# A new order of the first two groups and of the end in a recommendation tower on one core

### What is the reference?

```python
# 2048 samples, 27 features, tables of 1000 to 125000 rows of 128 floats
e = jnp.stack([tbl_f[ids[:, f]] for f in range(27)], axis=1)       # (2048, 27, 128)
x = jnp.einsum('bfd,bgd->bfg', e, e)
z = x[:, TRIL_I, TRIL_J]                                           # 351 dot products
h = jnp.concatenate([z, dense_ctx], axis=1)                        # (2048, 367)
h = jnp.maximum(h @ W_top1 + b_top1, 0.0)                          # 512
h = jnp.maximum(h @ W_top2 + b_top2, 0.0)                          # 256
y = h @ W_top3
```

### What does the change do?

The opening: the first two hot fills of group 1 go into the two banks of the layers (`mlp_ps`), which are still free, and the cold fills of group 0's second tile and its pair banks 1 to 3 are interleaved with them. ScalarE instead of VectorE localises group 0's ids. VectorE waits, before each subtraction, for its earlier one-hot columns and, after it, for the subtraction itself. Layer 1 is cut into halves. The end: the last group's pairs get a home of their own in the memory of the spent ids, all cold fills of the second tile come ahead of the pair banks, layer 1 of the group before stands between and after the pair banks, the pair moves are shared out anew, and ScalarE issues none of the last transfers. `EMPTIED` numbers the fills in the order in which ScalarE empties them.

```diff
@@ order()
+        b = g - 1
         if g == 0:
-            steps += hot[:3] + cold[0] + hot[3:] + [("pairs", g, 0)] + cold[1][:2] + [("pairs", g, 1)] + cold[1][2:]
+            steps += hot[:3] + cold[0] + hot[3:] + [("pairs", g, 0)]
+            first_cold = cold[1]
+            continue
+        if b == 0:
+            steps += [hot[0]] + first_cold[:2] + [("pairs", b, 1), first_cold[2], hot[1]] + first_cold[3:]
+            steps += [("pairs", b, 2), ("pairs", b, 3)]
         else:
-            b = g - 1
-            steps += [hot[0]] + ([("layer3", b - 1)] if b > 0 else [])
-            steps += [("pairs", b, 2), hot[1], ("pairs", b, 3), hot[2]] + cold[0][:2] + [hot[3]] + cold[0][2:4]
-            steps += hot[4:] + cold[0][4:] + [("layer1", b), ("pairs", g, 0)]
-            if g < LAST:
-                steps += cold[1][:2] + [("layer2", b, 0), ("pairs", g, 1)] + cold[1][2:] + [("layer2", b, 1)]
-            else:
-                steps += cold[1][:-1] + [("pairs", g, 1), cold[1][-1], ("pairs", g, 2), ("pairs", g, 3)]
-    return steps + [("layer2", LAST - 1, 0), ("layer2", LAST - 1, 1)]
+            steps += [hot[0], ("layer3", b - 1), ("pairs", b, 2), hot[1], ("pairs", b, 3)]
+        steps += [hot[2]] + cold[0][:2] + [hot[3]] + cold[0][2:4] + hot[4:] + cold[0][4:]
+        if g < LAST:
+            steps += [("layer1", b, 0), ("layer1", b, 1), ("pairs", g, 0)] + cold[1][:2] + [("layer2", b, 0)]
+            steps += [("pairs", g, 1)] + cold[1][2:] + [("layer2", b, 1)]
+        else:
+            steps += cold[1] + [("pairs", g, 0), ("pairs", g, 1), ("layer1", b, 0), ("pairs", g, 2), ("pairs", g, 3)]
+            steps += [("layer1", b, 1), ("layer2", b, 0), ("layer2", b, 1)]
+    return steps
...
+WAITING = [step for step in FILL if step[0] == "hot" and step[1] == 1 and step[2] < 2]
...
-        shares = {"dve": (STRIPS, STRIPS, 0, STRIPS - 1), "act": (0, 0, STRIPS, 1)}
+        shares = {"dve": (3, 1, 2, 2), "act": (1, 3, 2, 2)}
...
-    movers = (("sp", "pool"), ("pool", "act", "sp", "pool", "act"))[t]
+    movers = (("sp", "pool"), ("pool", "sp"))[t]
...
+        spent_ids = hot_ids[:, :, :].rearrange("p s (h c) -> p (s h) c", c=COLS).bitcast(F32)
+        homes_of_pairs = [work[:, 0:SLOTS, :]] * LAST + [spent_ids[:, 0:SLOTS, :]]
...
+        def fill_psum(step):
+            return mlp_ps[WAITING.index(step)] if step in WAITING else fill_ps[ring_place(step) % FILL_RING]
...
@@ ScalarE
-                        elif step[1] == LAST:
-                            complete_zt(act, LAST, P, COLS, lows_by("act", 1), z_last_in[1])
...
+            def localise_ids(step):
+
+                slot = HOT_FILL[step] % IDS_RING
+                act.wait_ge(hot_ids_in[slot], 16 * (HOT_FILL[step] // IDS_RING + 1))
+                act.wait_ge(first_row_ok, 2)
+                for width, k0, k1 in runs_of(step):
+                    ids = hot_ids[:, slot, k0 * COLS:k1 * COLS]
+                    n = WIDTHS.index(width)
+                    nc.scalar.activation(ids.bitcast(F32), ids, ACT.Identity, bias=minus_first_row[:, n:n + 1]
+                                         ).then_inc(hot_ids_local, 1)
...
@@ VectorE, make_low(k)
                 dve.wait_ge(hi_made, k + 1)
+
+                wait_count(dve, hot_made, 2 * min(k, N_HOT[0]))
                 nc.vector.tensor_tensor(table_lo[:, c0:c1, :], raw_table(k), table_hi[:, c0:c1, :].bitcast(F32),
                                         ALU.subtract).then_inc(lo_made, 1)
+                dve.wait_ge(lo_made, k + 1)
...
-            localise_ids(("hot", 0, 0))
...
-                        if k == tables_of(step)[0]:
+                        if k == tables_of(step)[0] and NEXT_HOT[step][1] > 0:
                             localise_ids(NEXT_HOT[step])
...
-                    if bank == 0:
+                    if bank == 0 and g < LAST:
                         wait_count(dve, z_in, g * (16 * Z_MOVES))
+                    elif bank == 0:
+                        dve.wait_ge(hot_made, len(PARTS))
+                        nc.vector.memset(zt[LAST], 0.0).then_inc(zt_clear, 1)
+                        dve.wait_ge(zt_clear, 2)
```

More of the change, by code:

```diff
@@ L109, with is_early, emptying, ring_place @@
 BANK = numbered("pairs")
+WAITING = [step for step in FILL if step[0] == "hot" and step[1] == 1 and step[2] < 2]
 NEXT_HOT = {a: b for a, b in zip(list(HOT_FILL), list(HOT_FILL)[1:])}
+def is_early(step):
+    return step[0] == "hot" and step[1] > 0 and step[2] < 2
+def emptying():
+    found, early = [], []
+    for step in STEPS:
+        if is_early(step):
+            early.append(step)
+        elif step in FILL:
+            found.append(step)
+        elif step[0] == "pairs" and step[2] == PAIR_BANKS - 1:
+            found, early = found + early, []
+    return {step: n for n, step in enumerate(found)}
+EMPTIED = emptying()
+RING = [step for step in FILL if step not in WAITING]
+def ring_place(step):
+    return RING.index(step)
 def strips_of(engine, g, bank):
     if g == LAST:
-        shares = {"dve": (STRIPS, STRIPS, 0, STRIPS - 1), "act": (0, 0, STRIPS, 1)}
+        shares = {"dve": (3, 1, 2, 2), "act": (1, 3, 2, 2)}
     else:
@@ L259, in build @@
         first_row = sb("first_row", [P, len(WIDTHS)])
+        minus_first_row = sb("minus_first_row", [P, len(WIDTHS)])
         ident = sb("ident", [P, P])
@@ L268, in build @@
         work = sb("work", [P, max(SLOTS + K2 + M2, (RAW_SLOTS - 1) * MAX_CHUNKS * DIM // COLS), COLS])
-        pair_cols = work[:, 0:SLOTS, :]
-        low_cols, zt = work[:, 0:LOW_SLOTS, :], work[:, LOW_SLOTS:SLOTS, :]
+        spent_ids = hot_ids[:, :, :].rearrange("p s (h c) -> p (s h) c", c=COLS).bitcast(F32)
+        homes_of_pairs = [work[:, 0:SLOTS, :]] * LAST + [spent_ids[:, 0:SLOTS, :]]
+        zt = [home[:, LOW_SLOTS:SLOTS, :] for home in homes_of_pairs]
+        low_cols = [home[:, 0:LOW_SLOTS, :] for home in homes_of_pairs]
         h1, h2 = work[:, SLOTS:SLOTS + K2, :], work[:, SLOTS + K2:SLOTS + K2 + M2, :]
@@ L327, in complete_zt @@
                 if low == 0:
-                    engine.dma_start(zt[row:row + DENSE, chunk, c0:c1],
+                    engine.dma_start(zt[g][row:row + DENSE, chunk, c0:c1],
                                      dense[:, g * COLS + c0:g * COLS + c1]).then_inc(landed, 16)
@@ L331, in complete_zt @@
                     from_row, slot = STRIP * place(low)[0], place(low)[1]
-                    engine.dma_start(zt[row:row + low, chunk, c0:c1],
-                                     low_cols[from_row:from_row + low, slot, c0:c1]).then_inc(landed, 16)
+                    engine.dma_start(zt[g][row:row + low, chunk, c0:c1],
+                                     low_cols[g][from_row:from_row + low, slot, c0:c1]).then_inc(landed, 16)
         def gathered(g, t, j):
             return 16 * sum(cold_fills(i)[j][1] for i in range(g + 1) if j < len(cold_fills(i)))
+        def fill_psum(step):
+            return mlp_ps[WAITING.index(step)] if step in WAITING else fill_ps[ring_place(step) % FILL_RING]
         def mlp_psum(m):
@@ L369, in move_pairs @@
                 for q in range(STRIPS):
-                    last = copy(pair_cols[STRIP * q:STRIP * q + PAIR_COLS, place(q + 1)[1]:, at:at + BANK_ROWS],
+                    last = copy(homes_of_pairs[g][STRIP * q:STRIP * q + PAIR_COLS, place(q + 1)[1]:, at:at + BANK_ROWS],
                                 frm[:, q::STRIPS, :])
@@ L441, in fill_bank @@
             def fill_bank(step):
-                n = FILL[step]
-                wait_count(pe, fill_moved, n + 1 - FILL_RING)
-                return fill_ps[n % FILL_RING]
+                if step in RING[FILL_RING:]:
+                    pe.wait_ge(fill_moved, EMPTIED[RING[ring_place(step) - FILL_RING]] + 1)
+                return fill_psum(step)
             def transposes(step):
@@ L479, in row_pairs @@
                 if bank % TILE_BANKS == 0:
-                    pe.wait_ge(fill_moved, 1 + max(FILL["cold", g, t, len(cold_fills(g)) - 1],
-                                                   FILL["hot", g, len(hot_fills(g)) - 1]))
+                    pe.wait_ge(fill_moved, 1 + max(EMPTIED["cold", g, t, len(cold_fills(g)) - 1],
+                                                   EMPTIED["hot", g, len(hot_fills(g)) - 1]))
                 wait_moved(pe, BANK[step] - 1)
@@ L489, in row_pairs, with layer1 @@
                 last.then_inc(pair_full, 1)
[L491 to L496, removed]
+            def layer1(g, half):
+                if half == 0:
+                    if g == 0:
+                        pe.wait_ge(w_in, 16 * N_W)
+                        pe.wait_ge(fill_moved, 1 + max(EMPTIED[step] for step in WAITING))
+                    pe.wait_ge(z_in, (g + 1) * (16 * Z_MOVES))
+                    wait_count(pe, y_done, g)
+                for m in range(half * K2 // 2, (half + 1) * K2 // 2):
                     for c in range(CHUNKS):
```

(47 more changed lines are left out.)

### What did one profiled run look like?

The page is one execution under the profiler, slowest core; times in us unless marked ns, Lnnn a source line. Parts: engine busy times, 40 slices in busy tenths (PEclk is TensorE's granted clock), DMA queues, the critical chain, the costliest instruction groups (busy, mean ns, idle before and its releaser), DMA issues.

```text
span 388.5 us, 15034 instructions
## 1 busy us (share of the span) xinstructions
PE 350.3 (90%) x6304; PEld 325.7 (84%) x6304; DVE 271.3 (70%) x1041; ACT 228.3 (59%) x494; POOL 278.5 (72%) x285
## 2 busy tenths in 40 slices
PE   0857749999899999999899999999999999999498
PEld 0857639998799989998789989998899989998387
DVE  1999985893579928894579927894679847972631
ACT  2468273855758465765757466765768375754623
POOL 4878877777777777777777777777777777774230
PEclk9999998999999999999999999999999999999769
DMA  7977353244232533225132532235222522221000
GB/s 259 378 221 245 83 160 84 60 114 142 51 84 56 164 84 76 59 67 147 49 84 56 166 83 78 58 71 140 51 78 64 146 60 52 57 60 42 6 13 2
DMA packets 20491, 38.39 MB, mean 99 GB/s; under 512 B 7048, under 2 KB 9288, under 8 KB 20424
## 3 DMA queue, kind: packets, MB, share of 16 engines
q0 software_dynamic: 8864, 17.37, 17.5%
q1 hardware_dynamic: 9472, 17.14, 14.2%
q10 hardware_dynamic: 2088, 2.92, 2.3%
HBM read 36.53 MB, written 0.01 MB: 94 GB/s over the span
## 4 chain that ended last, share of the span: by engine, by line
PE 54%; POOL 31%; issue 10%; DMA 3%; DVE 2%; DVEq 0%
POOL rows L431 31%; PE fill_ps L470 15%; PE fill_ps L471 14%; PE pair_ps L486 7%; PE mlp_ps L498 5%; PE mlp_ps L518 5%; PE fill_ps L453 4%; DVE work L370 2%; DMA rows<-tbl_d,ids_sb 2%; PE fill_ps L509 1%; DMA ids_sb<-ids_d 1%; PE mlp_ps L535 1%; PE fill_ps L527 0%; PE mlp_ps L527 0%; PE pair_ps L543 0%
## 5 line engine op out<-in xcount | busy, mean ns | idle before, releaser
L431 POOL DMA_INDIRECT rows<-tbl_d,ids_sb x264 | 271.1, 1027 | 83.1 <-issue 78.6
L723 DVE TENSOR_SCALAR one_hot<-hot_ids 128x256 fp32r<-128x256 f32 x760 | 184.1, 305 | 32.8 <-PE fill_ps L471 21.6
L470 PE MATMUL fill_ps<-one_hot,table_hi 128*128 128x256 f32 x760 | 191.3, 292 | 17.3 <-DVE one_hot L723 16.6
L471 PE MATMUL fill_ps<-one_hot,table_lo 128*128 128x256 f32 x760 | 186.7, 285 | 0.0
L470 PEld LDWEIGHTS fill_ps<-one_hot,table_hi 128*128 128x128 f32 x760 | 147.7, 194 | 18.7 <-issue 15.6
L471 PEld LDWEIGHTS fill_ps<-one_hot,table_lo 128*128 128x128 f32 x760 | 147.9, 195 | 0.2
L370 ACT COPY work<-pair_ps 26x112 f32<-26x112 f32 (+1 forms) x300 | 71.4, 238 | 61.1 <-PE pair_ps L486 57.7
L370 DVE COPY work<-pair_ps 26x112 f32<-26x112 f32 x212 | 54.8, 259 | 61.8 <-PE pair_ps L486 59.2
L598 ACT COPY et<-fill_ps 128x512 f32<-128x512 f32 (+1 forms) x72 | 76.3, 1187 | 3.4 <-PE fill_ps L453 3.1
L610 ACT COPY et<-fill_ps 128x512 f32<-128x512 f32 (+1 forms) x44 | 50.2, 1184 | 41.3 <-PE fill_ps L471 39.3
L486 PEld LDWEIGHTS pair_ps<-et 128*26 128x26 f32 x4096 | 45.1, 104 | 22.6 <-issue 14.3
(11 more groups left out here) (32 smaller groups left out, 62.3 us busy)
## 6 DMA issues: line engine op xcount, KB each, us to landing
hot_ids<-ids_hot_d SPq DMA_DIRECT2D x34, 256.0 KB, 4.1
rows<-tbl_d,ids_sb POOLq DMA_INDIRECT x264, 3.4
work<-tbl_d SPq DMA_DIRECT2D x5, 640.0 KB, 4.0
work<-tbl_d SPq DMA_DIRECT2D x4, 512.0 KB, 7.6
hot_ids<-ids_hot_d ACTq DMA_DIRECT2D x6, 256.0 KB, 7.3
w_sb<-w_d ACTq DMA_DIRECT2D x5, 256.0 KB
w_sb<-tbl_d SPq DMA_DIRECT2D x1, 640.0 KB, 3.9
w_sb<-tbl_d SPq DMA_DIRECT2D x1, 512.0 KB, 12.6
```

The costliest lines, as they stand in the source:

```text
L431: nc.gpsimd.indirect_dma_start(out=rows[:, t, c, :], out_offset=None, in_=tables[f], in_offset=bass.IndirectOffsetOnAxis(ap=ids_sb[:, tile ...
L470: nc.tensor.matmul(to, table_hi[:, CHUNK_AT[k] + c, :], hot, start=(c == 0), stop=False)
L471: last = nc.tensor.matmul(to, table_lo[:, CHUNK_AT[k] + c, :], hot, start=False, stop=(c == CHUNKS_OF[k] - 1))
L723: last = nc.vector.tensor_scalar(one_hot[:, (first + c - c0) % ONE_HOT_RING, :], ids, float(c), None, ALU.is_equal)
```

### How fast was the old version?

| what | value |
|---|---|
| median of 3 runs | 390.73 us (390.26 to 393.13) |
| the profiled execution's own time | 390.36 us |
| its span | 388.5 us |
| PE busy | 350.3 us (90%) |
| POOL busy | 278.5 us (72%) |
| DVE busy | 271.3 us (70%) |
| ACT busy | 228.3 us (59%) |
| chain that ended last | PE 54%, POOL 31%, issue 10%, DMA 3%, DVE 2% |

### Did it help?

Change in run time: +1.2%.

The changed kernel takes 395.24 us (median of 10 runs, 392.6 to 398.25), the kernel before 390.5 us (median of 10 runs on the same chips). The ratio is 1.0118, with a 95% interval of 1.0081 to 1.0156, so the change is slower by more than the measurement is uncertain. The median lies 0.74 us above the range that was forecast. The profiled execution took 394.02 us, which is still inside it, with a span of 392.2 us against 388.5 us.

The account below looks back on a forecast made before the run. TensorE and GpSimd's unbroken gathers were taken to bind together, so the end decides: later layer 1 against saved clock, a shorter last move and transfers on two queues, summed to about 1 us less; 389.8 us, range 384.0 to 394.5.

Parts of the forecast that it names:

- a busier opening: First groups: fills some of TensorE's idle time between 44 and 60 us, but brings no gathers forward; TensorE mostly waits later.
- TensorE waits for the last rows with the bulk of its work still to do: End: TensorE waits for rows until 358.2 us with four pair banks, layer 1 (5.3 us) and layer 2 still to do.
- The last rows: End of the gathers: last gather starts at 354.82 us, lands 3.4 us later, rows at about 358.2 us.
- The start of the last layer 1: End: the final layer 1 starts at 376 to 383 us, against 379.20 us before; the 9.3 us behind it stay.
- 5 us of layer 1 behind the rows: Last group: 5 us of layer 1 comes after the gathers, where before layer 1 ran ahead of that point.
- some 3 us of clock saved by denser work: TensorE at the end: denser work may save some 3 us of clock; layer 2 before ran at low clock for 6.47 us.
- a shorter last move: Move of the last pair bank: balanced shares cut it from 3.26 us to about 2.2 us.
- the 1 us less that was forecast: Whole kernel: the sum of the forecast's terms is about 1 us less than before.
- The named way to a slower time: End: idle wait drops TensorE's clock, layer 1 and layer 2 at half speed, about 395 us; slower by over 1% 0.17.

### Why was the prediction wrong?

**The main cause.** The new order of the last group puts layer 1 of the group before and the first two pair banks, which need none of the rows still under way, behind the last gathered rows. TensorE finished its look-ups at 350 us in either kernel, waited 4.28 us for the rows in the changed one, and then had the deferred work in front of it. With layer 1 alone moved back into that wait, and all else of the change kept, the kernel took 390.73 us, and the ratio to before fell from 1.0118 to 1.0040, some 3 us of the 390; with the whole old order of that group it took 391.36 us, a ratio of 1.0049. With the old opening and the new order of the end it stayed at 394.48 us, a ratio of 1.0130.

**Right in the outcome, not in the reason: the opening.** The forecast said that the gathers fill GpSimd's time without a pause, so that a busier opening only lets TensorE wait for rows later. With the new opening and the old end the kernel was indeed level with before (1.0005, 0.9975 to 1.0034), and the last look-up matmul started between 349.89 and 350.46 us in all seven profiles, with either opening. But TensorE did not wait longer for rows on the way there: from 65 to 345 us it waited 1.0 us for them in the changed kernel and 2.5 us before. In the first 65 us it was busy for 44.08 us instead of 39.88 us, at a granted clock of 0.95 instead of 0.97, and up to 350 us for 322.0 us instead of 319.4 us, with the same look-ups done; so a part of the gain in busy time was slower work.

**Right: TensorE waits for the last rows with the bulk of its work still to do.** The last rows were forecast for 358.2 us and came at 356.45 us: the last gather started 0.86 us earlier, and its rows took 2.49 us to land instead of 3.4 us. The start of the last layer 1 was put at 376 to 383 us and was 382.87 us in the profile: at the very end of that stretch.

**Wrong: what was set against it.** Against 5 us of layer 1 behind the rows the forecast set some 3 us of clock saved by denser work and 1.1 us of a shorter last move. These, the only terms that it gave a size, make 0.9 us more, and not the 1 us less that was forecast, so the sum did not follow from its own terms. "Denser work may save some 3 us of clock" was the mis-sized term. Layer 2 did come back to the full clock (3.62 us instead of 6.47 us), but the clock fell twice ahead of it: to 0.50 in the wait for the rows, and again to 0.50 at 364.5 us, after TensorE had stood for 2.32 us inside the second pair bank. The first fall hit the last transposes and the first banks (transposes and banks together 9.9 us instead of 8.4 us), the second the first half of layer 1 (layer 1 took 7.40 us instead of 5.34 us). The saving of 2.85 us was paid back by 3.6 us: the term came out as a cost of some 0.7 us.

**Wrong: the shorter last move was counted as a gain.** It did shrink, from 3.26 us to 2.16 us, but it was on the chain of neither kernel. In the kernel before, VectorE's moves on the chain were those of the first two banks:

```profile
357.14 8.83 DVE L370 COPY work<-pair_ps 26x112 f32<-26x112 f32 x32 [9.09 <-PE pair_ps L486]
```

Its last layer 1 came straight behind TensorE's own work, with only 0.23 us in which the weight load waited for a transfer. In the changed kernel TensorE runs from the landing of the rows to the last layer 1 with nothing of VectorE or the transfers between, so the better balance fell off the path altogether.

**The named way to a slower time.** That the wait drops the clock and all of layer 1 and layer 2 run at half speed was priced at about 395 us. That the time came out there is in part luck: only the first half of layer 1 was slow (4.54 us against 2.86 us), behind a gap within the pair banks and not behind the wait for the rows; layer 2 was not slow at all; and the wait of 4.28 us and the waits in the pair banks (4.6 us against 4.0 us) made the rest. In hindsight a slower time deserved to be the likeliest case: before, TensorE had filled that very time with the 5.3 us of layer 1, and the gains set against putting it off were unsure (the clock) or off the path (the last move).

**What stays open.** With layer 1 or the whole order of the last group put back, 0.4 to 0.5% remained. With the whole old order, it was gone when the old opening was put back as well (0.9993), and also when the old shares and queues were (1.0005). No single one of them is shown to be the cause. In the profile with the old order alone the last layer 1 takes 1.6 us longer than before, at the low clock behind a wait of 1.80 us for the last transfers; with the old opening as well, both are gone, though the shares and queues are the same, and with layer 1 alone moved back neither shows. The waits around the subtractions were not tried alone.

### What carries over to other kernels?

When a chain of gathers runs to the end without a pause, note when its last rows land, and keep all work that doesn't need them ahead of that point; putting it behind buys denser work later at the price of a wait now. A new order with fewer gaps need not keep the clock up: here it fell behind the one long wait and again behind a gap of 2.32 us, so ask which work stands behind each gap that is left. Before counting a faster move as a gain, see whether that move is on the chain at all, in the old order and in the new.

### What did the runs show of the hardware that was not expected?

With the new opening the early subtractions came into step with the gathers: in all four profiles with it, a gather begins just inside each of the four subtractions between 15 and 27 us. In the kernel before such hits are scattered (12.14, 25.36, 29.14, 37.14 and 45.15 us). The waits around the subtractions are the likely cause, but they were not tried alone. GpSimd in the chain of waits of the changed kernel (start, us):

```profile
12.16 1.99 POOL rows L472
14.45 0.94 POOL rows L472
15.70 1.99 POOL rows L472
17.99 0.94 POOL rows L472
19.24 1.99 POOL rows L472
```

The subtractions start at 12.10, 15.64, 19.18 and 22.72 us and take some 1.23 us: each time a gather begins 0.06 us into one and takes 1.99 us instead of 0.94 us. The 35th gather starts at 57.02 us instead of 55.48 us, 1.54 us later, but over all profiles it starts at 55.52 to 57.02 us with the new opening and at 55.48 to 55.77 us with the old one. By the last gather nothing of this is left: it starts at 352.79 to 353.96 us with the new opening and at 352.36 to 354.82 us with the old one. The Trainium skill, "SBUF — State Buffer", "SBUF: two separate sides", says that VectorE with two SBUF inputs locks out a GpSimd operation that reads SBUF, for the whole instruction, where VectorE starts first. A gather takes its ids from SBUF; that it reads them in this time is inferred. With that the trace agrees: each of these gathers begins after the subtraction and ends some 0.8 us behind its end.

Within the last group's pair banks TensorE has waits which the profile puts down to issue: 4.0 us before, 4.6 us after, and 6.6 us with four banks in a row, but only 1.6 and 2.0 us in the two profiles in which it waited over 4 us for ScalarE ahead of the last two banks. No run here tells what it waits for.
